# Spreading the first adjacency chunk over the projection stage, and the output projection over odd blocks in half tiles

## The chip, the cores and the metric

The kernel runs on one core of a Trainium2 chip. The metric is the device time of one execution in microseconds (us). Engines: TensorE (PE, its weight loads PEld), VectorE (DVE), ScalarE (ACT), GpSimd (POOL) and the sync engine's DMA queue (SP), which here issues every DMA. All engines run their own instruction streams in order and meet at semaphores.

## The reference, cut to what matters

For eight graphs of 2048 nodes with 256 features, one attention layer whose scores are biased by the logarithm of an adjacency matrix, with a residual and a layer norm behind it:

```python
q, k, v = (split_heads(x @ W.T) for W in (Wq, Wk, Wv))        # 8 heads of 32
scores  = einsum('bhqd,bhkd->bhqk', q, k) / sqrt(32)
attn    = softmax(scores + log(adj + 1e-6)[:, None], axis=-1)
out     = einsum('bhqk,bhkd->bhqd', attn, v).reshape(b, n, 256)
x       = layernorm(x + out @ Wo.T + bo)
```

adj is 8 x 2048 x 2048 in float32, 134 MB; x is 8 x 2048 x 256.

## The kernel before, in words

softmax(scores + log a) is computed as a * exp(scores - max) over its sum, so the adjacency enters as a product. There are two stages.

**Projection stage.** All 8 x 2048 rows are cut into 32 chunks of 512 rows (`NCH = 32`, four per batch). `project_chunk(n)` exists once per engine, and each engine runs n = 0 to 31. On PE, chunk n is: four products for q and k (f = 0 to 3, line 582, float16 in three partial products, so 24 matmuls of 512 columns), the transposes of x for chunk n + 1 (line 573, eight), from n = 10 on one "max" group of the first pass (line 598, twelve matmuls with 32 contraction rows), and the product for v (line 582, 24 matmuls of 256 columns). ACT and DVE write the results as a high and a low float16 half into a staging buffer (lines 767, 904), DVE also v (line 910), POOL adds the bias to x (line 1021). SP loads x for chunk n + 2 (line 346), issues what `early_loads(n)` holds, and stores high halves, low halves, v and x + bias to DRAM (lines 442, 445, 449), 512 KB each. Every staging buffer is double, and PE's accumulators are reused from chunk to chunk, so PE waits for ACT and DVE, these for SP's stores, and SP for them.

Beside this the stage prepares the first 512-query chunk of adj for batch 0, cut into 8 pieces of two key tiles, and the first two pieces of the second chunk. A piece is eight DMAs of 64 KB in runs of 128 bytes (`load_adj`, line 388), an addition of 1e-6 on ACT (`add_eps`, line 730) and two 32 x 32 block transposes on DVE (`turn_adj`, line 847), which land in `adjT`, keys on partitions. `EPS_CH = 1` and `TURN_CH = 2` put piece p's load into chunk 1 + p, its addition into the same chunk, and its two transposes one chunk later. The buffer between load and transpose, `adj_nat`, holds two pieces. SP also loads the first pass's k, q, v operands in chunks 6 to 19 (`KN_CH = 6`). The max groups run from chunk `MAX_CH = 10` to 30, and DVE reduces each group (line 853).

**Attention stage.** For each batch there are four query chunks (c) and two groups of four heads (g), so eight passes j = 2c + g, 64 in all. A pass has 16 blocks (u = 0 to 15): the first eight run over all keys for two of the heads (s = 0), the next eight for the other two (s = 1). A block i covers two key tiles and two heads, that is four score tiles of 128 keys x 512 queries, x = 0 to 3. The order on PE is written out by hand in `block_items`: the scores of two blocks ahead (`LB = 2`, line 644; each tile as two matmuls of 64 keys in the two column halves of the array), one max group for a later pass ("max", line 598), and the product with v ("pvd", line 697, float32, the two heads in the two column halves). An even block has five score tiles in it and an odd block three. ACT exponentiates the scores (lines 747, 752), POOL multiplies by adj in place (`weights_b`: line 1000 for even blocks, all four tiles; line 1004 for odd blocks, two tiles) and DVE does the other two tiles of odd blocks (`weights_a`, line 834), reduces the max group (line 853), and on even blocks transposes one adj tile (line 847). Scores go through a ring of three PSUM banks; a bank is taken again only when its reader (`consumed`) has signalled.

**The output projection of chunk c - 1** runs inside chunk c: four items ("proj", c - 1, t), t = 0 to 3, one for 128 queries each. Each uses a bank of the ring: PE multiplies the normalised attention `attnT` by `woT` (line 657, float32, two matmuls over the two head groups), DVE adds x + bias into `y` (line 892), takes statistics (line 894) and later aggregates them (line 897). `extra_items` places them at g = 0, u = 12, 13, 14, 15 (`PROJ_AT = 12`). In an odd block the item stands ahead of the max group; in an even block one score tile stands ahead of it, then the item, then the max group, then the other four. After that POOL computes the scale and shift of the layer norm (`norm_scalars`, lines 1030 to 1035) in block g = 1, u = 1, ACT applies them (`normalize`, line 757) after blocks 4, 6, 8 and 12 of g = 1 (`NORM_AT`), and SP at u = 13 stores `y`, waits for that store and loads the next x + bias into `y` (lines 399, 523). POOL also scales `attnT` by the softmax denominators once per pass, at u = 7 (`attn_scale`, line 1013). POOL's program runs two blocks ahead of PE's product with v.

Of the kernel before, what the change touches and what calls it, by code (L numbers as in the profile page):

```python
# [25 lines left out]
P = 128  # L26
# [24 lines left out]
LB = 2  # L51
# [2 lines left out]
VW = HD + 1  # L54
MAXP = QT * (N // 512)
MAX_AT = 11
PROJ_AT = 12
NORM_AT = (4, 6, 8, 12)
LEAD = 16
NCH = B * NC  # L60
PIECES = KT // 2
EPS_CH = 1
TURN_CH = 2
KN_CH = 6
MAX_CH = PIECES + TURN_CH


def block_of(i):
# [23 lines left out]
def extra_items(j, u, first, last):  # L92

    c, g = divmod(j, HG)
    items = []
    if g == 0 and PROJ_AT <= u < PROJ_AT + QT and not (first and c == 0):
        items.append(("proj", c - 1, u - PROJ_AT))
    return items


# [35 lines left out]
def score_items(i, order, last):  # L136
    return [] if last and i >= NBLK else [("s", i, x) for x in order]


def block_items(i, first, last):  # L140

    j, u = divmod(i, 2 * NW)
    extra = extra_items(j, u, first, last)
    if i % 2 == 0:
        ahead = (0,) if extra else (0, 1)
        return (score_items(i + LB, ahead, last) + extra + [("max",)]
                + score_items(i + LB, range(len(ahead), 4), last) + score_items(i + LB + 1, (2,), last) + [("pvd",)])
    return extra + [("max",)] + score_items(i + LB, (1, 0, 3), last) + [("pvd",)]


# [44 lines left out]
def attention_layer(nc, x, adj, wq, wk, wv, wo, bo, out):  # L195
    ctx = ExitStack()
    with ctx:
# [140 lines left out]
        def _(sp):  # L338
# [66 lines left out]

            def early_loads(n):

                if n in (EPS_CH, EPS_CH + 1):
                    load_adj(0, n - EPS_CH)
                elif EPS_CH + 2 <= n < EPS_CH + PIECES + 2:  # L410
                    piece = n - EPS_CH
                    sp.wait_ge(adjt_cp, 2 * piece - 2)
                    load_adj(piece // PIECES, piece % PIECES)
                if n == KN_CH:
                    for s in range(2):
                        sp.wait_ge(hi_stored[s], LEAD + 16 * NC // 2)
                        sp.wait_ge(lo_stored[s], LEAD + 16 * NC // 2)
                        sp.wait_ge(v_stored[s], LEAD + 16 * NC // 2)
                    sp.wait_ge(v_ones, 1)
                if n in (KN_CH, KN_CH + 4):  # L420
                    for r in range(2):
                        load_kn(0, (n - KN_CH) // 4, r)
                    load_qn(0, (n - KN_CH) // 4)
                if n == KN_CH + 6:
                    load_q(0, 0)
                if KN_CH + 7 <= n < KN_CH + 10:
                    load_k(0, 0, n - KN_CH - 7)
                if KN_CH + 10 <= n < KN_CH + 14:
                    load_v(0, 0, n - KN_CH - 10)
                if n == PLACE_CH:  # L430
                    place_maxima(0, 0)
# [55 lines left out]
            def attend_batch(b, first, last):  # L487
                V0 = NBLK * b
                for j in range(NPASS):
                    c, g = divmod(j, HG)  # L490
                    before = None if first and j == 0 else (b, j - 1) if j else (b - 1, NPASS - 1)
                    for u in range(2 * NW):
# [23 lines left out]
                            rcp_out(*before, 1)  # L516
                        if u == 5 and before:
                            rden_load(*before, 1)
                        if g == 1 and u == 13:
                            if not (first and c == 0):  # L520
                                store(b, c - 1)
                            sp.wait_ge(out_done, LEAD + 16 * (NC * b + c))
                            sp.dma_start(y[:, :, :].rearrange("p t d -> p (t d)"), xb_rows[bass.ds((NC * b + c) * P, P), :]
                                         ).then_inc(xres_in, 16)
# [26 lines left out]
        def _(pe):  # L551
# [96 lines left out]
            def ring_item(item, bank, b):  # L648
                kind, k = item[0], item[1]
                if kind == "s":  # L650
                    score(b, k, item[2], bank)
                else:
                    t = item[2]
                    if t == 0:
                        pe.wait_ge(attn_done, LEAD + HG * (NC * b + k + 1))
                    for g in range(HG):
                        mm = nc.tensor.matmul(bank[:, 0:D], attnT[:, k % 2, g, t * P:(t + 1) * P], woT[:, g, :],  # L657
                                              start=(g == 0), stop=(g == HG - 1))
                    mm.then_inc(proj_mm, 1)

            def ring_run(item, held, banks, b):
# [49 lines left out]
        def _(act):  # L711
# [50 lines left out]
            def project_chunk(n):  # L762
                s = n % 2
                act.wait_ge(hi_stored[s], LEAD + 16 * (n // 2))
                for f in range(4):
                    act.wait_ge(qk_ps, 4 * n + f + 1)
                    nc.scalar.activation(hi_st[:, s, f, :], ps[:, f, :], ACT.Copy, scale=DOWN).then_inc(hi_done, 1)  # L767
                if n < NCH - 1:
                    x_high(n + 1, (n + 1) % 2)
                if EPS_CH <= n <= EPS_CH + PIECES:  # L770
                    piece = n - EPS_CH
                    add_eps(0, piece // PIECES, piece % PIECES)
                if n == SPLIT_CH:
                    split_maxima(0, 0)
# [34 lines left out]
        def _(dve):  # L809
# [89 lines left out]
            def project_chunk(n):  # L899
                s = n % 2  # L900
                dve.wait_ge(lo_stored[s], LEAD + 16 * (n // 2))
                for f in range(4):
                    dve.wait_ge(hi_done, 4 * n + f + 1)
                    nc.vector.scalar_tensor_tensor(lo_st[:, s, f, :], ps[:, f, :], DOWN, hi_st[:, s, f, :],  # L904
                                                   ALU.mult, ALU.subtract).then_inc(lo_done, 1)
                if n < NCH - 1:
                    x_low(n + 1, (n + 1) % 2)
                dve.wait_ge(v_stored[s], LEAD + 16 * (n // 2))
                dve.wait_ge(v_ps, LEAD + n + 1)
                nc.vector.tensor_scalar(v_st[:, s].rearrange("p t d -> p (t d)"),  # L910
                                        ps[:, 2:4, :].rearrange("p a q -> p (a q)"), DOWN, None, ALU.mult
                                        ).then_inc(v_done, 1)
                if TURN_CH <= n < TURN_CH + PIECES:
                    for kt in (2 * (n - TURN_CH), 2 * (n - TURN_CH) + 1):
                        turn_adj(0, 0, kt)
                unit = early_unit(n)
                if unit:
                    max_out(0, *unit, mx_ps)
                if n == SPLIT_CH + 1:
                    turn_maxima(0, 0)  # L920
# [53 lines left out]
        def _(pool):  # L974
# [67 lines left out]
            def attend_batch(b, first, last):  # L1042
                for i in range(NBLK):
                    j, s, w = block_of(i)
                    c, g, u = j // HG, j % HG, NW * s + w
                    if not (last and i + LB >= NBLK):
                        weights_b(b, i + LB)
                    if u == 7 and not (first and j == 0):
                        attn_scale(*((b, j - 1) if j else (b - 1, NPASS - 1)))
                    if g == 1 and u == 1 and not (first and c == 0):  # L1050
                        norm_scalars(b, c - 1)
                if last:
                    attn_scale(b, NPASS - 1)
# [25 lines left out]
```

## Time and profile before

| | |
|---|---|
| runs, median (lowest to highest) | 4143.32 us (4141.65 to 4144.84), 3 runs |
| the profiled execution | 4144.27 us, span of the trace 4142.5 us |
| PE / PEld busy | 4021.9 us (97%) / 1321.8 us (32%) |
| POOL / DVE / ACT busy | 3708.3 (90%) / 3631.3 (88%) / 2609.4 us (63%) |
| mean granted TensorE clock | 0.993 |

The projection stage takes about the first 345 us, the attention stage the rest. Busy time of PE is drawn from modelled ends of pipelined matmuls, so it says little by itself; where PE has slack is read from the distance between starts of the same kind of work. DMA share is the mean busy share of the 16 DMA engines in a stretch and can pass 1 where packets overlap.

### The profile page before, as it was taken

The numbers are of one execution on the slowest core, as the hardware profiler recorded it, in microseconds if no ns is written. First come the engines' busy times: TensorE is split into PE (matmuls) and PEld (weight loads), VectorE is DVE, ScalarE is ACT, GpSimd is POOL, SyncE is SP. The second block draws the span as 40 slices with busy tenths as digits, with TensorE's granted clock in tenths as the row PEclk, the third lists the DMA queues.
The fourth block names the chain that finished last, engine by engine and source line by source line (L and its number), as shares of the span: only waits on it lengthen the run. The fifth ranks groups of instructions, "written<-read, shape, count | busy, mean of one in ns | idle before, by whom it ended". The sixth has DMA issues, their size and how long they took to land.

```text
span 4142.5 us, 94607 instructions
## 1 busy us (share of the span) xinstructions
PE 4021.9 (97%) x30992; PEld 1321.8 (32%) x30992; DVE 3631.3 (88%) x3619; ACT 2609.4 (63%) x4805; POOL 3708.3 (90%) x1259
## 2 busy tenths in 40 slices
PE   7899999999999999999999999999999999999997
PEld 4564222233332233323322333323222333322232
DVE  4677999999999999989999999989998999999992
ACT  3335666666666666666666666666666666666664
POOL 3226999999999999999999999999999999999997
PEclk9999999999999999999999999999999999999999
DMA  7985333543345333443345333543345433553320
GB/s 222 307 290 165 66 70 79 102 82 67 69 90 113 69 69 79 98 85 69 69 83 118 72 69 63 105 95 69 63 82 117 80 63 60 109 101 64 70 47 25
DMA packets 1434845, 395.37 MB, mean 95 GB/s; under 512 B 1281616, under 2 KB 1397456, under 8 KB 1434320
## 3 DMA queue, kind: packets, MB, share of 16 engines
q1 hardware_dynamic: 1434320, 388.87, 43.1%
q8 instruction: 268, 4.39, 0.5%
q14 instruction: 257, 2.11, 0.2%
HBM read 286.39 MB, written 84.41 MB: 90 GB/s over the span
## 4 chain that ended last, share of the span: by engine, by line
PE 37%; POOL 37%; issue 21%; SPq 4%; ACT 1%; DVE 1%; DMA 1%; POOLq 0%; ACTq 0%; DVEq 0%
POOL pw L1000 21%; PE ps L697 16%; POOL pw L1004 13%; PE ps L644 8%; PE ps L598 7%; PE ps L582 4%; SPq L388 2%; POOL attnT L1013 2%; ACT pw L752 1%; PE ps L657 1%; POOL rstd L1033 1%; PE ps L573 0%; SPq L449 0%; SPq L346 0%; DVE mpart L853 0%
## 5 line engine op out<-in xcount | busy, mean ns | idle before, releaser
L853 DVE TENSOR_REDUCE mpart<-ps 128x4 f32<-128x2048 f32 x1024 | 2340.4, 2286 | 233.5 <-PE ps L598 206.6
L1000 POOL TENSOR_TENSOR pw<-pw,adjT 128x2048 f32<-128x2048 f32 x512 | 2327.6, 4546 | 155.2 <-ACT pw L752 152.5
L752 ACT ACTIVATE pw<-ps 128x512 f32<-128x512 f32 x3072 | 1666.2, 595 | 1269.2 <-PE ps L644 1269.1
L697 PE MATMUL ps<-pw,vmain 128*33 128x512 f32 x8192 | 1936.5, 593 | 30.2 <-POOL pw L1000 27.4
L644 PE MATMUL ps<-qst,kmain 98*64 98x512 f16 x8192 | 1186.1, 387 | 33.7 <-ACT pw L752 17.5
L1004 POOL TENSOR_TENSOR pw<-pw,adjT 128x1024 f32<-128x1024 f32 x512 | 1216.7, 2376 | 0.3 <-ACT pw L752 0.2
L598 PE MATMUL ps<-knat,qnat 32*128 32x512 f16 x12288 | 847.3, 378 | 0.5 <-DVE mpart L853 0.4
L697 PEld LDWEIGHTS ps<-pw,vmain 128*33 128x33 f32 x8192 | 461.4, 110 | 831.2 <-issue 654.9
L834 DVE TENSOR_TENSOR pw<-ps,adjT 128x512 f32<-128x512 f32 x1024 | 680.0, 664 | 50.7 <-ACT ps L747 50.6
L644 PEld LDWEIGHTS ps<-qst,kmain 98*64 98x64 f16 x8192 | 375.5, 108 | 1004.0 <-issue 698.5
L747 ACT ACTIVATE ps<-ps 128x512 f32<-128x512 f32 x1024 | 621.7, 607 | 0.6 <-PE ps L644 0.6
L598 PEld LDWEIGHTS ps<-knat,qnat 32*128 32x128 f16 x12288 | 226.8, 92 | 713.9 <-DVE mpart L853 485.0
L847 DVE STREAM_TRANSPOSE adjT<-adj_nat 128x512 f32<-128x512 f32 x512 | 358.1, 701 | 0.0
L730 ACT ACTIVATE adj_nat<-adj_nat 128x1024 f32<-128x1024 f32 x256 | 269.8, 1054 | 75.5 <-DMA adj_nat<-in_adj 75.5
L1021 POOL TENSOR_TENSOR pw<-adjT,bo_b 128x1024 f32<-128x1024 f32 x32 | 75.2, 2350 | 249.2 <-DMA xb_rows<-pw 182.9
L582 PE MATMUL ps<-adjT,pw 128*128 128x512 f16 x768 | 172.5, 381 | 1.6 <-DVE adjT L823 1.6
L767 ACT ACTIVATE adjT<-ps 128x512 f16<-128x512 f32 x128 | 73.3, 596 | 142.4 <-PE ps L582 142.4
L657 PE MATMUL ps<-woT,attnT 128*128 128x256 f32 x512 | 145.5, 408 | 10.3 <-POOL attnT L1013 10.3
L904 DVE SCALAR_TENSOR_TENSOR adjT<-ps,adjT 128x512 f16<-128x512 f32 x128 | 81.7, 683 | 61.1 <-ACT adjT L767 61.1
L657 PEld LDWEIGHTS ps<-woT,attnT 128*128 128x128 f32 x512 | 88.1, 191 | 109.2 <-issue 102.0
L582 PEld LDWEIGHTS ps<-adjT,pw 128*128 128x128 f16 x768 | 75.5, 98 | 86.7 <-issue 1.9
L874 DVE COPY pvd_s<-ps 97x512 f32<-97x512 f32 x128 | 85.6, 669 | 19.1 <-issue 13.4
(39 smaller groups left out, 812.8 us busy)
## 6 DMA issues: line engine op xcount, KB each, us to landing
adj_nat<-in_adj SPq DMA_DIRECT2D x2048, 64.0 KB, 2.3
qk_parts<-adjT SPq DMA_DIRECT2D x64, 512.0 KB, 3.9
qst<-qk_parts SPq DMA_DIRECT2D x192, 128.0 KB, 2.7
kmain<-qk_parts SPq DMA_DIRECT2D x192, 128.0 KB, 3.2
adjT<-in_x SPq DMA_DIRECT2D x32, 512.0 KB, 7.3
v_rows<-pw SPq DMA_DIRECT2D x32, 512.0 KB, 4.7
xb_rows<-pw SPq DMA_DIRECT2D x32, 512.0 KB, 5.9
knat<-qk_parts SPq DMA_DIRECT2D x32, 512.0 KB, 5.3
```

Of the source, the lines that this page charges most:

```text
L582: mm = nc.tensor.matmul(out, left[l][k], right[r][k], start=(i == 0 and k == 0), stop=(i == len(pairs) - 1 and k == DT - 1))
L598: mm = nc.tensor.matmul(banks[:, h, :], qnat[rows, k % 2, l, t * P:(t + 1) * P], knat[rows, g, r, kc * 512:(kc + 1) * 512], start=(i == 0) ...
L644: mm = nc.tensor.matmul(bank[half * 64:half * 64 + 64, :], kmain[:, g, h, keys], qst[:, j % 2, h, :], start=True, stop=True)
L657: mm = nc.tensor.matmul(bank[:, 0:D], attnT[:, k % 2, g, t * P:(t + 1) * P], woT[:, g, :], start=(g == 0), stop=(g == HG - 1))
L697: mm = nc.tensor.matmul(pvd[h * 64:h * 64 + VW, :], vmain[:, g, 2 * w + x // 2, 2 * s + h, :], pw[:, i % RB, x, :], start=(w == 0 and x < ...
L747: nc.scalar.activation(bank, bank, ACT.Exp, scale=SCALE).then_inc(exp_a, 1)
L752: nc.scalar.activation(pw[:, i % RB, x, :], bank, ACT.Exp, scale=SCALE).then_inc(exp_b, 1)
L834: nc.vector.tensor_tensor(pw[:, i % RB, x, :], bank, adjT[:, c % 2, 2 * w + 1, :], ALU.mult).then_inc(mul_a, 1)
L847: nc.vector.transpose(adjT[:, cc % 2, kt, :], adj_nat[:, kt // 2 % 2, kt % 2, :]).then_inc(adjt_cp, 1)
L853: nc.vector.tensor_reduce(mpart[:, k % 2, :, t, kc], banks, AX_X, ALU.max).then_inc(max_red, 1)
L1000: nc.gpsimd.tensor_tensor(both, both, adjT[:, c % 2, 2 * w:2 * w + 2, :].unsqueeze(2) .to_broadcast([P, 2, 2, QC]), ALU.mult).then_inc(mul ...
L1004: nc.gpsimd.tensor_tensor(slot[:, 0:2], slot[:, 0:2], adjT[:, c % 2, 2 * w, :].unsqueeze(1).to_broadcast([P, 2, QC]), ALU.mult).then_inc(m ...
```

## The change

The first part moves the early adj work. `EPS_CH` becomes 12 and pieces come every second chunk: piece p is loaded in chunk 11 + 2p, gets its addition in chunk 12 + 2p, and its tiles are transposed one per chunk, tile kt in chunk 13 + kt. Before, loads were in chunks 1 to 10; now they are in chunks 11, 13, ... 29. From its third piece on, SP still waits for the transposes of the piece two before. `MAX_CH` stays 10.

The second part moves the four output projections of a chunk to (g, u) = (0, 13), (0, 15), (1, 1), (1, 3), all odd blocks, so that even blocks keep one order, and splits each 128-query matmul into two of 64 queries, into the two partition halves of the same bank: four matmuls per item for two. `norm_scalars` goes from g = 1, u = 1 to u = 5, `normalize` from blocks 4, 6, 8, 12 to 8, 10, 12, 14, and the store of `y` with the reload from u = 13 to u = 15. The four projections behind the last chunk also use the halves.

```diff
--- before.py
+++ after.py
@@ -54,15 +54,14 @@
 VW = HD + 1
 MAXP = QT * (N // 512)
 MAX_AT = 11
-PROJ_AT = 12
-NORM_AT = (4, 6, 8, 12)
+PROJ_AT = ((0, 13), (0, 15), (1, 1), (1, 3))
+NORM_AT = (8, 10, 12, 14)
 LEAD = 16
 NCH = B * NC
 PIECES = KT // 2
-EPS_CH = 1
-TURN_CH = 2
+EPS_CH = 12
 KN_CH = 6
-MAX_CH = PIECES + TURN_CH
+MAX_CH = 10
 
 
 def block_of(i):
@@ -93,8 +92,8 @@
 
     c, g = divmod(j, HG)
     items = []
-    if g == 0 and PROJ_AT <= u < PROJ_AT + QT and not (first and c == 0):
-        items.append(("proj", c - 1, u - PROJ_AT))
+    if (g, u) in PROJ_AT and not (first and c == 0):
+        items.append(("proj", c - 1, PROJ_AT.index((g, u))))
     return items
 
 
@@ -142,9 +141,8 @@
     j, u = divmod(i, 2 * NW)
     extra = extra_items(j, u, first, last)
     if i % 2 == 0:
-        ahead = (0,) if extra else (0, 1)
-        return (score_items(i + LB, ahead, last) + extra + [("max",)]
-                + score_items(i + LB, range(len(ahead), 4), last) + score_items(i + LB + 1, (2,), last) + [("pvd",)])
+        return (score_items(i + LB, (0, 1), last) + [("max",)]
+                + score_items(i + LB, (2, 3), last) + score_items(i + LB + 1, (2,), last) + [("pvd",)])
     return extra + [("max",)] + score_items(i + LB, (1, 0, 3), last) + [("pvd",)]
 
 
@@ -405,11 +403,10 @@
 
             def early_loads(n):
 
-                if n in (EPS_CH, EPS_CH + 1):
-                    load_adj(0, n - EPS_CH)
-                elif EPS_CH + 2 <= n < EPS_CH + PIECES + 2:
-                    piece = n - EPS_CH
-                    sp.wait_ge(adjt_cp, 2 * piece - 2)
+                piece, late = divmod(n + 1 - EPS_CH, 2)
+                if not late and 0 <= piece < PIECES + 2:
+                    if piece >= 2:
+                        sp.wait_ge(adjt_cp, 2 * piece - 2)
                     load_adj(piece // PIECES, piece % PIECES)
                 if n == KN_CH:
                     for s in range(2):
@@ -516,7 +513,7 @@
                             rcp_out(*before, 1)
                         if u == 5 and before:
                             rden_load(*before, 1)
-                        if g == 1 and u == 13:
+                        if g == 1 and u == 15:
                             if not (first and c == 0):
                                 store(b, c - 1)
                             sp.wait_ge(out_done, LEAD + 16 * (NC * b + c))
@@ -654,8 +651,10 @@
                     if t == 0:
                         pe.wait_ge(attn_done, LEAD + HG * (NC * b + k + 1))
                     for g in range(HG):
-                        mm = nc.tensor.matmul(bank[:, 0:D], attnT[:, k % 2, g, t * P:(t + 1) * P], woT[:, g, :],
-                                              start=(g == 0), stop=(g == HG - 1))
+                        for half in range(2):
+                            rows = slice(half * 64, half * 64 + 64)
+                            mm = nc.tensor.matmul(bank[rows, 0:D], attnT[:, k % 2, g, t * P + half * 64:t * P + half * 64 + 64],
+                                                  woT[:, g, :], start=(g == 0), stop=(g == HG - 1))
                     mm.then_inc(proj_mm, 1)
 
             def ring_run(item, held, banks, b):
@@ -767,8 +766,8 @@
                     nc.scalar.activation(hi_st[:, s, f, :], ps[:, f, :], ACT.Copy, scale=DOWN).then_inc(hi_done, 1)
                 if n < NCH - 1:
                     x_high(n + 1, (n + 1) % 2)
-                if EPS_CH <= n <= EPS_CH + PIECES:
-                    piece = n - EPS_CH
+                piece, late = divmod(n - EPS_CH, 2)
+                if not late and 0 <= piece <= PIECES:
                     add_eps(0, piece // PIECES, piece % PIECES)
                 if n == SPLIT_CH:
                     split_maxima(0, 0)
@@ -910,9 +909,8 @@
                 nc.vector.tensor_scalar(v_st[:, s].rearrange("p t d -> p (t d)"),
                                         ps[:, 2:4, :].rearrange("p a q -> p (a q)"), DOWN, None, ALU.mult
                                         ).then_inc(v_done, 1)
-                if TURN_CH <= n < TURN_CH + PIECES:
-                    for kt in (2 * (n - TURN_CH), 2 * (n - TURN_CH) + 1):
-                        turn_adj(0, 0, kt)
+                if 0 <= n - EPS_CH - 1 < KT:
+                    turn_adj(0, 0, n - EPS_CH - 1)
                 unit = early_unit(n)
                 if unit:
                     max_out(0, *unit, mx_ps)
@@ -1047,7 +1045,7 @@
                         weights_b(b, i + LB)
                     if u == 7 and not (first and j == 0):
                         attn_scale(*((b, j - 1) if j else (b - 1, NPASS - 1)))
-                    if g == 1 and u == 1 and not (first and c == 0):
+                    if g == 1 and u == 5 and not (first and c == 0):
                         norm_scalars(b, c - 1)
                 if last:
                     attn_scale(b, NPASS - 1)
```

## Rows read from the trace of the kernel before

**Rows 1.** The page's first line.

```profile
span 4142.5 us, 94607 instructions
```

**Rows 2.** Windows: start:end, length, busy per engine, PEclk, DMA share, GB/s.

```profile
65.00:165.00 100.00, 79.94 (x472) 48.35 (x472) 53.05 (x73) 32.94 (x57) 17.87 (x8) 0.90 0.95 270
...
175.00:185.00 10.00, 10.00 (x75) 6.20 (x72) 7.10 (x8) 3.83 (x8) 2.35 (x1) 1.00 1.06 342
...
275.00:285.00 10.00, 10.00 (x72) 5.96 (x70) 7.56 (x9) 3.37 (x6) 2.35 (x1) 1.00 0.73 264
...
1000.00:1120.00 120.00, 118.68 (x934) 36.20 (x926) 111.15 (x109) 80.17 (x148) 114.42 (x40) 1.00 0.35 67
```

**Rows 3.** Timeline (start, us, engine, line, what), PE in the projection stage: transposes of x.

```profile
22.13 1.04 PE L573 MATMUL ps<-ident,adjT 128*128 128x128 f32 x8
30.80 1.04 PE L573 MATMUL ps<-ident,adjT 128*128 128x128 f32 x8
...
165.04 1.09 PE L573 MATMUL ps<-ident,adjT 128*128 128x128 f32 x8 [0.49 <-DMA adjT<-in_x]
...
336.79 1.04 PE L573 MATMUL ps<-ident,adjT 128*128 128x128 f32 x8
```

**Rows 4.** Timeline, SP's queue: the eight issues of one piece of adj.

```profile
41.01 6.70 SPq L388 DMA_DIRECT2D adj_nat<-in_adj  x8
```

**Rows 5.** Timeline, PE in the attention stage: blocks without and with a projection.

```profile
463.94 1.89 PE L697 MATMUL ps<-pw,vmain 128*33 128x512 f32 x8
...
467.18 1.89 PE L697 MATMUL ps<-pw,vmain 128*33 128x512 f32 x8
...
468.90 0.60 PE L644 MATMUL ps<-qst,kmain 98*64 98x512 f16 x4
...
470.86 1.89 PE L697 MATMUL ps<-pw,vmain 128*33 128x512 f32 x8
...
472.68 0.83 PE L598 MATMUL ps<-knat,qnat 32*128 32x512 f16 x12
...
508.97 1.89 PE L697 MATMUL ps<-pw,vmain 128*33 128x512 f32 x8
...
514.16 1.89 PE L697 MATMUL ps<-pw,vmain 128*33 128x512 f32 x8
...
515.98 0.73 PEld L657 LDWEIGHTS ps<-woT,attnT 128*128 128x128 f32 x4 [0.84 <-issue]
...
517.04 0.83 PE L598 MATMUL ps<-knat,qnat 32*128 32x512 f16 x12
...
518.47 1.89 PE L697 MATMUL ps<-pw,vmain 128*33 128x512 f32 x8
```

**Rows 6.** Timeline, PE, product with v: one query chunk, and a wait for POOL.

```profile
1004.22 1.89 PE L697 MATMUL ps<-pw,vmain 128*33 128x512 f32 x8
...
1032.03 1.89 PE L697 MATMUL ps<-pw,vmain 128*33 128x512 f32 x8
1036.57 1.91 PE L697 MATMUL ps<-pw,vmain 128*33 128x512 f32 x8 [0.69 <-POOL pw L1000]
...
1121.52 1.89 PE L697 MATMUL ps<-pw,vmain 128*33 128x512 f32 x8
```

**Rows 7.** Timeline, POOL around the projections.

```profile
499.40 1.32 POOL L1013 TENSOR_TENSOR attnT<-attnT,rden 128x512 f32<-128x512 f32 x1
...
524.42 4.54 POOL L1000 TENSOR_TENSOR pw<-pw,adjT 128x2048 f32<-128x2048 f32 x1 [2.60 <-ACT pw L752]
...
539.39 0.20 POOL L1030 TENSOR_TENSOR rstd<-mv,ln_eps 128x4 f32<-128x4 f32 x1
...
541.08 4.54 POOL L1000 TENSOR_TENSOR pw<-pw,adjT 128x2048 f32<-128x2048 f32 x1
```

**Rows 8.** Timeline, DVE in an odd block with a projection.

```profile
517.15 0.42 DVE L892 TENSOR_TENSOR y<-ps,y 128x256 f32<-128x256 f32 x1 [0.36 <-PE ps L657]
...
518.12 2.29 DVE L853 TENSOR_REDUCE mpart<-ps 128x4 f32<-128x2048 f32 x1
```

## The prediction

> **What bounds the kernel now.** I read the windows by stage first, then the timeline of PE in each stage, then the queues and engines that stand behind PE's gaps.
>
> The projection stage has two speeds. The distance between transposes of x is the length of a chunk: 30.80 - 22.13 = 8.67 us between the first two, where neither adj nor a max group is in the way; from 165.04 to 336.79 there are 18 intervals of 9.54 us, each with a max group; and from 22.13 to 165.04 twelve intervals take 142.91 us, 11.9 us each [rows 3]. The reader is to see in the windows that PE is busy 79.94 of 100 us in the slow stretch and 10.00 of 10 later, while the DMA engines stand at 0.95 there and at 0.73 later [rows 2]. In the slow stretch SP's queue issues eight adj DMAs in every chunk, 6.70 us for one piece [rows 4], between the loads of x and the stores that everything else turns on.
>
> In the attention stage PE sets the pace. The product with v starts 3.24 us after the one before it in an odd block (463.94 to 467.18) and 3.68 us in an even one (467.18 to 470.86) [rows 5], 6.92 us a pair, and sixteen pairs make 110.7 us. One query chunk takes 1121.52 - 1004.22 = 117.30 us [rows 6]. The rest, 6.6 us, has two parts. Blocks with a projection take 514.16 - 508.97 = 5.19 us (even) and 518.47 - 514.16 = 4.31 us (odd) [rows 5], that is 1.51 and 1.07 us more, and two of each make 5.16 us. And PE waits for POOL after POOL's scaling of attnT: 1036.57 - 1032.03 is 4.54 us, 0.86 more than 3.68 [rows 6]; with smaller waits elsewhere this is the remaining 1.4 us. POOL's waits during the projections, 2.60 us in one place [rows 7], are then PE's delay seen from POOL, not a bound of their own.
>
> **The change part by part.**
>
> *Early adj.* Without adj, the twelve intervals up to 165.04 would be ten of 8.67 and two of 9.54 (max groups begin in chunk 10), 105.8 us for 142.9. What is taken away is at most 37.1 us. The same 80 issues, 10 additions and 16 transposes come back in chunks 11 to 29, one piece in two chunks:
> - DVE gets one transpose in each of chunks 13 to 28. It is busy 7.56 of 10 us there [rows 2], some 7.2 of a 9.54 us chunk; a transpose goes over a quarter of the elements that a max reduction reads in 2.29 us [rows 8], 0.6 us by that estimate, so it fits with over 1 us left. ACT (3.37 of 10) has room as well. I cost both at nothing; PE's own work covers them. If that cover is gone, PE waits by what exceeds it, up to 0.6 us in 16 chunks, 10 us.
> - SP: 6.70 us per two chunks. The stores of that chunk are queued behind it; they are needed when the same staging buffer comes round two chunks later. Hidden by itself.
> - The DMA engines. An ordinary chunk needs 0.73 x 9.54 = 7.0 us of them [rows 2]. One piece: the slow stretch held 0.95 x 100 us for 8.4 chunks of 7.0, which leaves 4.3 us a piece (some of it the first k and q operands); the attention stage spends at most 0.35 x 117.3 / 8 = 5.1 us a piece with all else in it [rows 2]. I take 4, an estimate from these two. A pair of chunks then needs 18.0 of 19.1 us, 0.94, as much as the slow stretch sustained. But chunks 12 to 19 also load q, k and v: the window at 175 stands at 1.06 [rows 2], 3 us a chunk above the ordinary one for the three k chunks; v, in runs as short and half as many bytes, an estimated 2 us in each of four. Chunks 11 to 19 sum to 9 x 7.0 + 5 x 4 + 9 + 8 + 1 = 101 us of DMA in 85.9 us. At a share of 1.06 that is 9 us too long, at 0.95 20 us. The double buffers let a transfer be late by roughly half a chunk, 5 us, before PE waits. So PE loses 4 to 15 us there, and little in chunks 20 to 30. I take 9.
>
> Gain of this part: 37 - 9 = 28 us, bounds 14 (20 us lost, and 3 more from the waits of the addition on a late piece) and 37.
>
> *Output projection.* Two even blocks go back to 3.68 us, and four odd blocks carry an item each. What an item costs on PE is read from the distances: a product with v is followed by scores after 468.90 - 467.18 = 1.72 us and by the max group after 472.68 - 470.86 = 1.82 us; with an item between, the max group comes after 517.04 - 514.16 = 2.88 us, 1.06 more, and 0.10 of that lies ahead of the item (515.98 - 514.16 = 1.82, against 1.72) [rows 5]. The product with v is eight float32 records of 512 columns in 1.72 us, two at a time in the two column halves: 0.43 us for two records together. A record of 256 columns is half of that, 0.215 us. An item in halves is eight such records; two at a time, 4 x 0.215 = 0.86 us, against 1.06. So the item costs 0.86 if nothing is lost, 1.06 if the halves bring nothing; I take 0.90.
>
> DVE's own work for an item is 518.12 - 517.15 = 0.97 us [rows 8] and an aggregation; a pair of blocks lasts 6.92 + 0.90 = 7.8 us, DVE's 111.15 of 120 us [rows 2] are 6.8 us in each of a chunk's sixteen pairs, with four items of some 1.1 us among them: 6.5 us in a pair without an item, 7.6 in one with it. It fits. Only at u = 0 and 1 of g = 1, where DVE also copies the accumulator of 512 columns (0.4 to 0.85 us by the 0.42 us of an addition of 256 columns [rows 8]), is it 0.2 to 0.7 us over, of which the pair before has 0.2 left. I cost it at nothing, and keep 0.5 us per chunk, 15 us, for the range.
>
> The waits for POOL. In the projection blocks POOL catches up fully, since PE is slow there; then it loses the normalisation (541.08 - 539.39 = 1.69 us) and, six blocks later, the scaling (1.32 us) [rows 7]. Before, the sum of both led to the wait of 0.86. Now they come within two blocks, at u = 5 and 7 of g = 1, right behind the last item: 1.69 + 1.32 less the lead that POOL can hold, and one pair less to regain it in. I put 0.1 us more per chunk; nothing more if the lead is what it was, up to 1.7 more if POOL had no lead at all. The scaling of the other pass is unchanged.
>
> SP's store of y with the reload of x + bias moves from u = 13 to 15, ahead of a piece of adj: that piece starts some 3 us later, and is wanted at u = 2 of the next pass, three blocks on. What is queued behind it are the copies out of the accumulator and the next q. I cost it at nothing; if the piece is late, ACT and then PE wait by 1 to 2 us per chunk.
>
> Sum: 5.16 - 4 x 0.90 - 0.1 = 1.46 us per chunk, for 31 chunks (the 32nd projects in the tail) 45 us. Bounds: 0.86 and no loss, 53 us; 1.06 and 0.1, 25 us; with 1.7 lost to POOL as well, -27 us.
>
> **Together**: the profiled execution took 4144.27 us (span 4142.5 [rows 1] and 1.8 around it); less 28 and 45 this is 4071. The median of the runs is 0.95 us below that execution: 4070.
>
> **The rivals.**
> - *The early stage gives back what it took* (0.13). The pieces cost PE the same wait wherever they stand, 37 us for ten, since SP's 6.70 us and the DMA share are the same. For it: the share of 0.95 and 1.06. Against it: only one piece in two chunks, and 18 intervals at exactly 9.54 while the share was between 0.73 and 1.06. Then 4143 - 45 = 4098.
> - *The transfers are hidden altogether* (0.13). By bytes, chunks 11 to 19 carry 264 GB/s x 9.54 us x 9 = 22.7 MB, 2.6 of adj and about 3 of q, k and v, 28.3 MB; at the 342 GB/s of the window at 175 that is 83 of 85.9 us. Then the gain is 37: 4061. The Trainium skill (DMA: Bandwidth & Descriptors, Specifications) puts the limit of memory at about 358 GB/s a core, by which it would be 79 us and also hidden; the trace moved 342 with the engines full.
> - *The halves bring nothing* (0.15): an item stays at 1.06, the gain of this part is 25: 4090.
> - *Weight loads bind the halves* (0.07), the one on the other side. Four loads of 128 columns took 0.73 us [rows 5], 0.18 each. Eight loads that are no shorter take 1.46 us, and if they don't lie beside the matmuls of the other half, an item costs 0.86 + 1.46 = 2.3 us; 4 x 2.3 - 5.16 = 4.0 us per chunk, 125 us, less 28: 4240. It makes the whole slower from about 1.52 us an item on (4 x 1.52 - 5.16 = 0.92, 28 us). Against it: the same loads of the product with v lie beside its matmuls, as eight records in 1.72 us show. The Trainium skill (TensorEngine Tiling (Array Packing), Restrictions) says that column tiling switches the fast weight load off, which speaks for it; no row here shows a 64-column load of float32.
>
> **How the numbers follow.** Forecast 0.52 (4071, own range 4052 to 4090), early stage gives back 0.13, hidden altogether 0.13, halves bring nothing 0.15, weight loads 0.07. The range 4050 to 4105 takes in all but the last and the fringes. 0.2% is 8 us, about what can be told from no change. Slower by more than that: most of the last rival, 0.07. Within it: 0.03, where the early stage gives back all and POOL's waits grow. Faster: 0.90.
>
> **What would show it.** Transposes of x 8.67 us apart up to chunk 10 and 9.54 after, with gaps in chunks 13 to 20 whose releaser is a DMA or ACT waiting for adj; the attention stage starting 28 us earlier; blocks with an item at about 4.15 us and even blocks at 3.68 throughout; a query chunk at 115.8 us; POOL's waits moved to u = 13 to 3, and PE's wait for POOL after the scaling at 0.9 to 1.1 us. Odd blocks above 4.3 us would prove the halves wrong, intervals of 11 us or more after chunk 11 the DMA estimate.

## The result

The kernel after took 4125.61 us (median of 5 runs, 4116.54 to 4129.81), the kernel before 4143.32 us beside it (4139.52 to 4146.78): a ratio of 0.9952, interval 0.9939 to 0.9965. It is 0.5% faster, 18 us, where 73 were forecast; the time lies above the range of 4050 to 4105. The profiled execution took 4127.91 us, 16.4 less than that of before.

A window of after (columns as in [rows 2]; the last but one is the DMA share):

```profile
65.00:165.00 100.00, 93.61 (x631) 58.03 (x630) 64.41 (x80) 36.85 (x64) 23.47 (x10) 0.99 0.95 302
```

The early stretch that held 79.94 us of PE work now holds 93.61. The transposes of x on PE, after, answer [rows 3]:

```profile
23.15 1.04 PE L570 MATMUL ps<-ident,adjT 128*128 128x128 f32 x8
31.82 1.04 PE L570 MATMUL ps<-ident,adjT 128*128 128x128 f32 x8
...
149.03 1.04 PE L570 MATMUL ps<-ident,adjT 128*128 128x128 f32 x8
...
164.34 1.97 PE L570 MATMUL ps<-ident,adjT 128*128 128x128 f32 x8 [5.61 <-DMA adjT<-in_x]
...
210.82 1.61 PE L570 MATMUL ps<-ident,adjT 128*128 128x128 f32 x8 [3.21 <-DMA adjT<-in_x]
...
321.75 1.04 PE L570 MATMUL ps<-ident,adjT 128*128 128x128 f32 x8
```

They stand 8.67 us apart up to chunk 10, as forecast. But from first to last there are 298.6 us, and ten intervals of 8.67 with twenty of 9.54 are 277.5: 21.1 us of stalls are left, where before had 314.66 - 277.5 = 37.2. The brackets say what PE waited for: a load of x, late among the adj DMAs. The stage gives 16 us.

In the attention stage the clock to read is POOL's scaling of attnT, once per pass. Two ordinary passes of after, then two over a boundary of batches. There are seven boundaries; the first batch and the last stand outside the loop over batches, so at five of the seven each engine's program jumps back to the top of that loop, and this is one of the five:

```profile
1012.62 1.27 POOL L1011 TENSOR_TENSOR attnT<-attnT,rden 128x512 f32<-128x512 f32 x1
1068.31 1.28 POOL L1011 TENSOR_TENSOR attnT<-attnT,rden 128x512 f32<-128x512 f32 x1
1128.52 1.27 POOL L1011 TENSOR_TENSOR attnT<-attnT,rden 128x512 f32<-128x512 f32 x1
...
1244.42 1.27 POOL L1011 TENSOR_TENSOR attnT<-attnT,rden 128x512 f32<-128x512 f32 x1
1307.97 1.26 POOL L1011 TENSOR_TENSOR attnT<-attnT,rden 128x512 f32<-128x512 f32 x1
1371.17 1.27 POOL L1011 TENSOR_TENSOR attnT<-attnT,rden 128x512 f32<-128x512 f32 x1
```

The same over that boundary in before:

```profile
1265.36 1.27 POOL L1013 TENSOR_TENSOR attnT<-attnT,rden 128x512 f32<-128x512 f32 x1
1323.25 1.28 POOL L1013 TENSOR_TENSOR attnT<-attnT,rden 128x512 f32<-128x512 f32 x1
1385.33 1.28 POOL L1013 TENSOR_TENSOR attnT<-attnT,rden 128x512 f32<-128x512 f32 x1
```

An ordinary query chunk takes 1128.52 - 1012.62 = 115.90 us, against 117.30 [rows 6]: the gain of 1.4 us is there. The two passes over the boundary take 126.75 us, against 119.97 in before. All seven boundaries, in this way, sum to 870.3 us after and 838.8 before. They lose 31.5 us, the other passes gain 33.0, and the attention stage from first to last scaling is 1.6 us shorter (3681.6 against 3683.1), not 45.

What is late there is seen on three engines. SP's queue of after around the boundary (start, us that the issues take):

```profile
1267.12 0.42 SPq L397 DMA_DIRECT2D out<-y  x1
1272.96 0.37 SPq L520 DMA_DIRECT2D y<-xb_rows  x1
1273.58 5.03 SPq L386 DMA_DIRECT2D adj_nat<-in_adj  x8
...
1287.36 9.81 SPq L354 DMA_DIRECT2D kmain<-qk_parts  x12
1297.50 4.05 SPq L386 DMA_DIRECT2D adj_nat<-in_adj  x8
```

And of before:

```profile
1281.80 0.44 SPq L399 DMA_DIRECT2D out<-y  x1
1284.95 0.36 SPq L523 DMA_DIRECT2D y<-xb_rows  x1
...
1287.60 5.25 SPq L388 DMA_DIRECT2D adj_nat<-in_adj  x8
...
1301.91 9.44 SPq L356 DMA_DIRECT2D kmain<-qk_parts  x12
1311.68 4.07 SPq L388 DMA_DIRECT2D adj_nat<-in_adj  x8
```

SP stores y, waits until the store is complete, reloads y, issues a piece of adj, jumps, and then issues twelve loads of k ahead of the next piece. After waits 5.84 us between store and reload (1267.12 to 1272.96), before 3.15, and the wait now begins two blocks later. PE of after, then ACT of after, then PE and ACT of before:

```profile
1267.39 1.89 PE L696 MATMUL ps<-pw,vmain 128*33 128x512 f32 x8
...
1276.10 1.94 PE L696 MATMUL ps<-pw,vmain 128*33 128x512 f32 x8
...
1300.18 1.89 PE L696 MATMUL ps<-pw,vmain 128*33 128x512 f32 x8
1305.15 0.89 PE L641 MATMUL ps<-qst,kmain 98*64 98x512 f16 x4 [3.09 <-ACT pw L751]
...
1308.20 2.95 PE L696 MATMUL ps<-pw,vmain 128*33 128x512 f32 x8
```

```profile
1303.56 1.06 ACT L729 ACTIVATE adj_nat<-adj_nat 128x1024 f32<-128x1024 f32 x1 [5.28 <-DMA adj_nat<-in_adj]
```

```profile
1288.33 1.89 PE L697 MATMUL ps<-pw,vmain 128*33 128x512 f32 x8
...
1294.72 1.89 PE L697 MATMUL ps<-pw,vmain 128*33 128x512 f32 x8
```

```profile
1317.69 1.06 ACT L730 ACTIVATE adj_nat<-adj_nat 128x1024 f32<-128x1024 f32 x1 [0.84 <-DMA adj_nat<-in_adj]
```

The piece behind the jump is issued 1297.50 - 1276.10 = 21.4 us after PE's first product with v of the new batch; in before, 1311.68 - 1294.72 = 17.0, and there ACT waited 0.84 us for this piece already. Now it is later still: ACT waits 5.28 us ahead of its addition, with the exponentials queued behind it, and the block on PE takes 1308.20 - 1300.18 = 8.02 us instead of 3.68. The jump itself is not what changed: the waits over the attention stage (column: us in all, times, longest) put the five jumps (PE, "issue") at the same sum, and ACT's waits for adj at another. After:

```profile
ACT adj_nat L729 <- DMA adj_nat<-in_adj: 32.5, 7, 5.3
...
PE ps L641 <- issue: 12.7, 5, 3.3
```

Before:

```profile
PE ps L644 <- issue: 12.9, 5, 2.7
...
ACT adj_nat L730 <- DMA adj_nat<-in_adj: 3.8, 3, 1.5
```

Seven late pieces, one per boundary, at the two without a jump as well. The jump shown above is the worst of after's five (8.71 us from product to product); the others took 6.35 to 7.20, as before's 6.35 to 7.24.

### The profile page after: what moved, and what is told of

It is laid out like the page before. It is cut to its first block, busy times and chain, and to the rows that moved or that the text cites. A ratio compares the mean times of both kernels' runs of the same rounds, so it can differ in the third digit from the quotient of the medians.

```text
span 4126.1 us, 95631 instructions
## 1 busy us (share of the span) xinstructions
PE 4007.0 (97%) x31504; PEld 1313.3 (32%) x31504; DVE 3629.3 (88%) x3619; ACT 2611.0 (63%) x4805; POOL 3709.7 (90%) x1259
## 4 chain that ended last, share of the span: by engine, by line
POOL 44%; PE 31%; issue 21%; SPq 1%; DMA 1%; DVE 1%; ACT 1%; POOLq 0%; ACTq 0%; DVEq 0%
POOL pw L998 25%; POOL pw L1002 16%; PE ps L696 13%; PE ps L641 7%; PE ps L595 6%; PE ps L579 4%; POOL attnT L1011 2%; POOL rstd L1031 1%; DMA adjT<-in_x 1%; PE ps L570 1%; PE ps L656 1%; SPq L386 1%; ACT pw L751 1%; DVE mpart L852 0%; SPq L354 0%
## 5 line engine op out<-in xcount | busy, mean ns | idle before, releaser
L729 ACT ACTIVATE adj_nat<-adj_nat 128x1024 f32<-128x1024 f32 x256 | 269.4, 1052 | 36.5 <-DMA adj_nat<-in_adj 36.4
L656 PE MATMUL ps<-woT,attnT 128*64 128x256 f32 x1024 | 133.6, 384 | 10.3 <-POOL attnT L1011 10.3
L656 PEld LDWEIGHTS ps<-woT,attnT 128*64 128x64 f32 x1024 | 73.0, 139 | 106.9 <-issue 87.8
```

The source lines that it names most:

```text
L729: nc.scalar.activation(part, part, ACT.Copy, bias=ADJ_EPS).then_inc(eps_done, 1)
```

## The experiments

Two things were to be explained: the attention stage that gives nothing (theory: the store of y with its wait, now just ahead of the jump, makes the next piece late), and 21 us of early stalls where 9 were forecast (SP's queue, the time at which the pieces come, or the DMA engines themselves). The rivals stand in each expectation.

**The store of y back at u = 13** (and the normalisation two blocks earlier, since the store follows it).

```diff
-NORM_AT = (8, 10, 12, 14)
+NORM_AT = (6, 8, 10, 12)
-                        if g == 1 and u == 15:
+                        if g == 1 and u == 13:
```

> The changed kernel with y's normalization at blocks 6, 8, 10, 12 of g = 1 and its store and reload back at u = 13; all else as changed. Theory A (the store with its wait for completion at u = 15 lies right ahead of the jump back of the batch loop; SP reaches the next batch some 6 us late, the first adj piece of the batch comes late to ScalarE, and the jump itself lasts longer): the two passes around a batch boundary go from 126.8 us back to about 118.5 (119.9 before, less 1.4 from the projections), in six boundaries 50 us, and about 3 us at the first and last: 4125.6 - 50 = 4073 to 4080. ScalarE's wait for adj in the attention stage falls from 32.5 us to about 4. Theory B (the boundary is longer because projections now stand on both sides of g = 0 and g = 1, or because of the loop's code): boundaries stay at 126 us, the time at 4120 to 4130.

Measured: 4094.72 us, ratio 0.9882 (0.9867 to 0.9897). The attention stage shrinks from 3681.6 to 3646.7 us, by 34.9, and the seven boundaries from 870.3 to 835.5, by 34.8: all of it comes from there. Its waits:

```profile
PE ps L641 <- issue: 12.7, 5, 2.8
ACT adj_nat L729 <- DMA adj_nat<-in_adj: 7.5, 5, 3.3
```

The theory's cause holds, and the 4120 us or more of its rival falls. The time is some 15 us above the theory's figure. It took 118.5 us for a boundary; the five with a jump took 120.3 to 121.3, still some 5 us over the ordinary 115.9. Five later versions have this attention stage too, and their traces give 833.6 to 839.1 us for the seven boundaries: a difference of less than some 5 us between two such sums tells nothing.

**The store stays at u = 15; the wait and the reload go to u = 7 of the next chunk.** This takes the wait alone from ahead of the jump.

```diff
+                        if g == 0 and u == 7 and not (first and c == 0):
+                            reload(NC * b + c - 1)
                         if g == 1 and u == 15:
                             if not (first and c == 0):
                                 store(b, c - 1)
-                            sp.wait_ge(out_done, LEAD + 16 * (NC * b + c))
-                            sp.dma_start(y, xb_rows[...])
```

> The changed kernel with the store of y left at u = 15 of g = 1, but the wait for its completion and the reload of y moved to u = 7 of g = 0 of the next chunk, behind the jump. Theory A1 (it is SP's wait ahead of the jump that makes the next batch's transfers late): ScalarE's wait for adj in the attention stage goes from 32.5 us to under 8 and about 5 of the 8 us per boundary come back, 32 us: about 4094; the jump stays long, since the 512 KB store still runs beside it. Theory A2 (the store's traffic beside the jump is all of it): little comes back, 4115 to 4126.

Measured: 4109.36 us, 0.9918 (0.9904 to 0.9932), between what its two theories asked for. The boundaries of this trace sum to 846.9 us, so 23.4 of the 34.8 come from SP's wait; by the medians of the runs it is 16 of 31. ACT's waits:

```profile
ACT adj_nat L734 <- DMA adj_nat<-in_adj: 21.4, 7, 4.4
```

The rest goes with the place of the store, or with that of the normalisation, which the first experiment moved as well. At the boundary shown above the eight issues of the next piece, now right behind the store, took 7.50 us instead of 5.03. Whether the store's traffic, the normalisation or something else makes up the rest was not separated.

**Each part alone.** Before with the early adj of after:

> The kernel before with the first part of the change alone: adj pieces in chunks 11 to 29, one transpose per chunk. By the trace of the changed kernel the transposes of x end 15 us earlier (321.75 for 336.79): if the two parts are independent, 4143 - 15 = 4128, with stalls of 21 us in chunks 13 to 26. Rival (the early stage's gain depends on what comes behind it, or is noise of one trace): 4134 or more, or 4115 as I predicted for this part (28 us).

Measured: 4130.18 us, 0.9969 (0.9958 to 0.998). Before with the projections, normalisation and store of after:

> The kernel before with the second part alone: projections in halves in odd blocks, normalization and store later. If the parts are independent and the second gains 1.4 us in a query chunk inside a batch and gives back about 8 us at each of six loop boundaries: 4143 - 2, between 4138 and 4145. Rival (the second part gains 40 us and the loss at the boundaries comes from the first part): 4100.

Measured: 4137.41 us, 0.9986 (0.9977 to 0.9995); ACT's waits for adj 33.3 us in 7, boundaries 862.6 us. The loss at the boundaries comes with the second part alone, and the gains of 12 and 5 us make 17, the whole's 18 but for noise.

**The halves.** The first kernel above with full tiles of 128 queries in the same odd blocks:

```diff
-                        for half in range(2):
-                            rows = slice(half * 64, half * 64 + 64)
-                            mm = nc.tensor.matmul(bank[rows, 0:D], attnT[...64 queries...], woT[:, g, :], ...)
+                        mm = nc.tensor.matmul(bank[:, 0:D], attnT[...128 queries...], woT[:, g, :], ...)
```

> The kernel of the first experiment (store of y at u = 13), with the output projection in full tiles of 128 queries again, in the same odd blocks. By the rows of before an item in full tiles costs 1.06 us of TensorE, by the changed kernel's trace 0.865 in halves (4.11 for 3.245 us): 124 items on the path make 24 us more, 4094.7 + 24 = 4119; odd blocks with an item 4.31 us. Rival (the gain comes from the place in odd blocks alone, and halves cost the same): 4095, odd blocks at 4.11.

Measured: 4113.54 us (0.9931, 0.9918 to 0.9945), 19 us more. And before with the halves as its only change:

> The kernel before with nothing but the output projection in halves, in its old place u = 12 to 15. If an item is 0.2 us cheaper wherever it stands: 4142 - 24 = 4118, blocks with an item 4.11 (odd) and about 5.0 us (even). Rival (in even blocks the item's place behind one score tile sets the cost, not the tile): half of it, 4130.

Measured: 4123.29 us (0.995, 0.9936 to 0.9963), 21 us less than before: this edit alone does what the whole change did. PE in one of its odd blocks:

```profile
1092.39 1.89 PE L699 MATMUL ps<-pw,vmain 128*33 128x512 f32 x8
1094.11 1.03 PE L659 MATMUL ps<-woT,attnT 128*64 128x256 f32 x8
...
1096.50 1.89 PE L699 MATMUL ps<-pw,vmain 128*33 128x512 f32 x8
```

The block takes 4.11 us, the item 4.11 - 3.24 = 0.87; the item starts 1.72 us behind the product with v, so the 0.10 us ahead of a full tile [rows 5] is gone too. The full tile of before, in the block of [rows 5]:

```profile
515.98 1.13 PE L657 MATMUL ps<-woT,attnT 128*128 128x256 f32 x4
```

It takes 1.13 us where the halves take 1.03. About half of the 0.20 us that the halves save lies ahead of the item, the other half inside it.

**What the early stalls are.** All but the fourth start from the kernel with the store at u = 13 (22.8 us of stalls). One piece in three chunks, from chunk 1 on, instead of one in two from chunk 11:

> The kernel of the first experiment (store at u = 13) with one early adj piece in three chunks, from chunk 1 to 28, for one in two from 11 to 29. Theory D (DMA traffic of adj beside q, k, v and the stores is over what the engines carry in chunks 12 to 20): the same traffic over 30 chunks leaves some 6 us of stalls for 21, last transposes at about 307 us for 322, 4094.7 - 15 = 4080. Rival S (each piece costs a fixed stall because SP's queue is held for 7 to 11 us by its eight issues): 21 us stay, 4095. Rival (pieces beside the shorter chunks 1 to 10 cost more): 4100 or more.

Measured: 4092.69 us, stalls 17.5, between what theories D and S asked for; the time is not apart from the 4094.72 of the kernel that it started from. The loads of the first q, k and v moved from chunks 12 to 19 to chunks 7 to 10, before the first piece:

> The kernel of the first experiment (store at u = 13) with the loads of the first pass's q, k and v in chunks 7 to 10 for 12 to 19. If the stalls come from these loads beside adj, chunks 13 to 20 run at 9.54 us and some of the loss moves to chunks 7 to 11, where the engines have 7.0 of 8.67 us taken: total stalls 8 to 15 us for 22, 4082 to 4089. If adj pieces cost PE the same wherever they stand, 22 us stay: 4095.

Measured: 4095.22 us, stalls 24.0, of which 17.5 now stand in chunks 9 to 13: moving work about in a full stage moves the stalls. The early pieces issued from GpSimd's queue instead of SP's:

```diff
-                    load_adj(piece // PIECES, piece % PIECES)          (SP, early_loads)
+                        load_adj_early(piece // PIECES, piece % PIECES)  (POOL, add_bias)
```

> The kernel of the first experiment (store at u = 13), with the ten early adj pieces issued from GpSimd's own DMA queue, in the same chunks, so that SP's queue holds only x, q, k, v and the stores. Theory D (DMA traffic): the bytes and runs are the same, stalls of 12 to 25 us in chunks 13 to 26 stay, 4085 to 4100. Theory S (SP's queue is held by the eight issues, 10 us a piece in that stretch, and x comes late behind them): stalls fall under 6 us, 4079. A third way: issues on GpSimd cost that engine more than SP's did, and x + bias comes late: 4110.

Measured: 4086.91 us, 0.9863 (0.9848 to 0.9878), stalls 11.4, just under the range of theory D and well over that of S: about half of the stalls came from SP's queue, which the issues of a piece had kept for 7 to 11 us. This with one piece in three chunks:

> Store at u = 13, early adj from GpSimd's queue, and one piece in three chunks from chunk 1 on: what was best of the runs so far, together. If the two remedies of the early stage add, stalls of 4 to 8 us for 11: 4080 to 4084; if spreading brings as little as it did on SP's queue (17.5 for 22), 4084 to 4088.

Measured: 4086.81 us, stalls 13.8; the two remedies don't add. Last, the first eight pieces in runs of 512 bytes for 128, with the same bytes, issues and queue; the adjacency of the first query chunk then holds other elements, so the time alone is of use:

```diff
+                        sp.dma_start(adj_nat[:, piece % 2, kt % 2, i * P:(i + 1) * P],
+                                     adj_rows[c * QC + at:c * QC + at + P, cols:cols + P])
```

> The kernel of the first experiment (store at u = 13); the first eight early adj pieces are read as rows of adj in runs of 512 bytes for runs of 128, the same eight issues of 64 KB a piece on SP in the same chunks. The first query chunk's adjacency holds other elements by this. Theory D (the short runs keep the DMA engines busy: a quarter as many packets for the same bytes): stalls in chunks 13 to 26 fall from 22 us to under 8, the issues of a piece from 7 to 11 us to about 4 to 5. Theory S (eight issues hold SP's queue whatever they carry): more than 15 us stay. From the run with GpSimd's queue (11 us left) I expect something near 8.

Measured: 4078.05 us, 0.9839 (0.9823 to 0.9856), stalls 4.6. SP's issues of a piece in this kernel, and in the changed kernel:

```profile
136.44 4.74 SPq L388 DMA_DIRECT2D adj_nat<-in_adj  x8
156.53 4.62 SPq L388 DMA_DIRECT2D adj_nat<-in_adj  x8
```

```profile
138.74 10.98 SPq L386 DMA_DIRECT2D adj_nat<-in_adj  x8
164.74 10.19 SPq L386 DMA_DIRECT2D adj_nat<-in_adj  x8
```

The windows of both, the kernel with long runs first:

```profile
115.00:215.00 100.00, 97.68 (x689) 58.30 (x688) 76.61 (x90) 39.52 (x66) 21.18 (x9) 1.00 1.01 317
```

```profile
115.00:215.00 100.00, 88.73 (x594) 51.58 (x592) 67.20 (x78) 34.94 (x58) 18.77 (x8) 0.95 0.96 279
```

The engines are full in both, but move 317 GB/s with the long runs and 279 with the short ones. With the long runs SP still issues the pieces, in less than half the time, and 4.6 us of stalls are left: it was the short runs that made the issues long. No version here has long runs and the right elements, so what it costs to have both is not shown. The Trainium skill (DMA: Bandwidth & Descriptors, Why small descriptors are slow) names a fixed overhead of each packet as one reason why short runs are slow. These windows agree in kind.

**What is left at a boundary.** The GpSimd-queue version with the twelve loads of k moved from u = 1 to 3 to u = 6, 8 and 10, so that the piece behind the jump doesn't stand behind them:

```diff
-                            if j == 0:
-                                load_k(b, 1, u - 1)
+                        if u in (6, 8, 10) and j == 0:
+                            load_k(b, 1, u // 2 - 3)
```

> The version with the store of y at u = 13 and the early adj in GpSimd's queue, and one more edit: the twelve loads of k for the second pass of a batch (kmain), which stood in SP's queue at u = 1, 2 and 3 of the batch's first pass, behind the jump of the loop and around the batch's first piece of adj, go one row each to u = 6, 8 and 10. Theory Q (what is left of the loss at a boundary of batches comes from SP's queue being full there, so that the first piece of adj is late): the chunk intervals over a boundary, 59.4 and 61.9 us, fall by about 2 us together, ACT's waits for adj in the attention stage fall from 12.4 us to below 6, and with 5 to 7 boundaries 4087 becomes 4073 to 4079. Theory J (what is left is the jump itself, with the engines' queues empty behind it): intervals unchanged, 4084 to 4090.

Measured: 4084.67 us, 0.9859 (0.9843 to 0.9876). ACT's waits for adj in the attention stage fall from 12.4 us to nothing, as Q said, and the boundaries from 837.5 to 831.7 us, little more than such sums differ among themselves; the time is not apart from the 4086.91 before it, as J said. Q named what was left of the late pieces, and it was worth less than Q put on it: the version with long runs, with the same attention stage, had only 2.0 us of these waits and still 836.7 us of boundaries. What remains is mostly the five jumps, 6.8 us from product to product on average for 3.68 elsewhere, in either version. By its median this is the fastest version that computes the reference, 58 us below before.

## Why the prediction missed

- *The projection item, 0.90 us (0.86 to 1.06)*: the size is right, 0.87, and the halves are worth 19 to 21 us; the reason was given only in part. The prediction counted 4 x 0.215 us for the records of the halves, two at a time. A full tile is four records of 256 columns, and its last three start 0.216 us apart in the trace of before: by the same count it is 0.86 us as well, so lying side by side gains nothing over a full tile. What the full tile pays, 0.20 us, lies at its seam with the product ahead of it. Its first weights are loaded only as the item starts, at 515.98 [rows 5]; the first weights of the halves are loaded 0.43 us ahead of the item, beside the product with v, as the weight loads of the block above show (the item starts at 1094.11):

```profile
1093.68 0.14 PEld L659 LDWEIGHTS ps<-woT,attnT 128*64 128x64 f32 x2 [0.32 <-issue]
1094.11 0.57 PEld L659 LDWEIGHTS ps<-woT,attnT 128*64 128x64 f32 x6 [0.29 <-issue]
```

  That the late load is the cause is read from these rows; no run changed it alone. The rivals "the halves bring nothing" and "weight loads bind" fall: the loads lie beside the matmuls. A load of 64 columns took 0.14 us on average, one of 128 took 0.19. The Trainium skill (TensorE: Matmul & The Clock Gate, Weight-path perf modes) restricts the fast weight load to types other than FP32; by that, the rule cited for the last rival has nothing to take from a float32 product. The trace is in line with it.
- *A query chunk, 115.8 us*: right inside a batch, 115.9; of the 1.4 us, 0.7 come from the odd blocks and 0.7 from the halves (the chunk is 116.6 us with full tiles in odd blocks). PE's wait for POOL after the scaling came out at 0.87 us on average and 0.9 at most, in 31 places, 0.2 longer than before where 0.1 was taken. POOL's waits moved to the places named.
- *31 such chunks, 45 us*: this is the step that failed, in the sentence on SP: "I cost it at nothing". Seven chunks end at a boundary of batches, and there the store cost what all others gained. Of the 43 us that are missing some 42 are lost at these boundaries, and the first experiment gave 34.8 of them back. The fallback of that sentence had the mechanism, ACT and then PE waiting for a late piece, but named the wrong piece and place. It looked at the piece directly behind the store, which has three blocks of slack; the late one is the next, behind the jump and twelve loads of k. And it priced it at 1 to 2 us in every chunk; measured are 4.5 us of loss per boundary, where 1.46 of gain were forecast, and nothing elsewhere. That 1 to 2 us in 31 chunks would have come near the total is chance. The rows and windows shown were all from inside a batch. SP's queue and ACT over a jump of before would have shown 17.0 us from PE's first product to the piece and 0.84 us of waiting: no slack at all. With the store back at u = 13 the distance at this boundary is 18.2 us, and ACT waits 3.29 us (7.5 us in 5 places in all).
- *Early adj, 37 - 9 = 28 us (14 to 37)*: the sign and the bounds hold, the size doesn't: 37.2 - 21.1 = 16. The term of 9 us of stalls was mis-sized, 21 us being measured, and the sign that the prediction named against its DMA estimate is there: six intervals of 11 us or more after chunk 11, the longest 15.31 (149.03 to 164.34 above). It counted transfers by bytes and share, with 4 us for a piece; it took SP's 6.70 us as hidden by itself. In the full stretch the issues of a piece took 10 to 11 us, and loads of x were queued behind them; the runs on GpSimd's queue and with long runs, 11.4 and 4.6 us of stalls, put it down to the queue and to the short runs. The rival "the early stage gives back all" falls, "hidden altogether" too.
- *The sum*: 28 + 45 = 73 forecast, 16.1 + 1.6 measured, less 1.0 by which the first transposes came later in this execution. With the store at u = 13 the second term is 3683.1 - 3646.7 = 36.4, of the 45, and that kernel's profiled execution is 47.7 us below before's.

## What to carry to other kernels

When a DMA with a wait for its completion is moved in an in-order queue, follow that queue past the next jump of the loop, and find the first transfer behind it that has no slack; a place that is free in the middle of a loop can be the dearest at its end. A cost per iteration is to be multiplied only by the iterations that look like the one that was read: look at one boundary of every loop as well. In a stage whose DMA engines are full, ask for the length of the runs before asking for a better time to issue them.

## What had not been expected of the hardware

- A late operand cost more than its wait here. Windows of after around the late piece (columns as above; the third from the end is the granted clock):

```profile
1300.00:1305.00 5.00, 2.06 (x12) 0.47 (x10) 2.07 (x1) 1.44 (x3) 2.39 (x1) 1.00 0.76 117
1305.00:1308.00 3.00, 2.65 (x22) 1.05 (x24) 1.82 (x3) 2.47 (x6) 2.34 (x2) 0.82 0.94 145
1308.00:1311.00 3.00, 3.00 (x10) 0.56 (x6) 2.86 (x3) 1.18 (x3) 3.00 (x3) 0.61 0.78 120
```

  PE had work for 2.06 of 5.00 us, and then the granted clock fell; its mean over the last 3 us is 0.61 of full speed, so most of that stretch ran at the lower of its two levels, 1.2 and 2.4 GHz. The product with v took 2.95 us there for 1.89, and the block 8.02 us for 3.68, 4.34 more, for a wait of 3.09.
- Issuing is not of fixed price: the same eight DMAs kept SP's queue 4.05 us in the attention stage and 10.98 in the full one.
- A jump of the loop left PE idle for 2.0 to 3.3 us each time ("issue" in the waits). The Trainium skill (Runtime: NRT & Kernel Launch, Instruction fetch mechanics) says that after a taken branch whose target is not among the instructions at hand the engine has to wait until a DMA has fetched it. That fits; no run here took the jump away.
- In after it took 4.61 to 5.84 us from the issue of the store to the reload at the five boundaries with a jump, 2.95 and 3.25 us at the two without, and 2.95 to 3.73 elsewhere but for one of 4.60; in before it took 2.96 to 3.42 throughout. Why it is slow ahead of a jump stays open.
